# Turned values and squares in other buffers, and the slot attention's four lists in another order

### Which function is being tuned?

```python
def step(carry, xs):
    Sk, Sv = carry
    q_t, k_t, v_t, w_t, g_t, b_t = xs
    gt = jnp.exp(g_t)
    bw = b_t[:, :, None] * w_t
    Sk = Sk * gt[:, :, None, :] + k_t[..., :, None] * bw[:, :, None, :]
    Sv = Sv * gt[..., None] + bw[..., None] * v_t[:, :, None, :]
    s = jnp.einsum('bhd,bhdm->bhm', q_t, Sk) * SCALE
    a = jax.nn.softmax(s, axis=-1)
    o_t = jnp.einsum('bhm,bhmd->bhd', a, Sv)
    return ((Sk, Sv), o_t)
```

### What does the change do?

The multiset of operations stays the same. Two destinations change: the turned values, scaled by c4, go to WTa and WTb, no longer to columns 1536:2048 of GWVa and GWVb, and the squares of the outputs go to CAa and CAb, no longer to columns 0:512 of QKa and QKb. All four lists are put in another order, with waits to match. TensorE's list of a pair now holds work of pairs n-1, n-2 and n-3 (it held n, n-1 and n-2), so the start of the loop is shifted by one and `pair(16, 2, ...)` is added at its end. Of the diff, the parts on which the text below bears:

```diff
 TensorE
-                        if before:
-                            pe.wait_ge(sigmoid_a_by_act, m * 2 + 2)
-                        for c in range(2):
-                            last = nc.tensor.matmul(PS[2][:, :], WA[:, 3, c, :], XT[:, c, gp * 1024 + 0:gp * 1024 + 0 + 512], start=(c == 0), stop=(c == 1))
+                    if earlier:
+                        pe.wait_ge(values_a_by_act, l + 1)
+                        for e in range(2):
+                            last = nc.tensor.transpose(tile(PS[3][:, 0:256], e), tile(Pa[:, 2, :], e), IDENT[:, :])
+                        last.then_inc(turned_a_by_pe, 1)
+                        pe.wait_ge(level_a_by_dve, l * 6 + 1)
...
+                        if earlier:
+                            pe.wait_ge(sigmoid_a_by_act, m * 2)
...
+                            last = nc.tensor.matmul(PS[2][:, :], WA[:, 3, c, :], XT[:, c, gq * 1024 + 0:gq * 1024 + 0 + 512], start=(c == 0), stop=(c == 1))
...
-                        pe.wait_ge(weights_b_by_dve, l * 7 + 7)
...
-                                last = nc.tensor.matmul(PS[6 + r][:, j * 64:j * 64 + 64], tile(GWVb[:, 1536:2048], j)[64 * r:64 * r + 64, :], part(QKb[64 * r:64 * r + 64, 512:768], j), start=True, stop=True)
...
+                        pe.wait_ge(weights_b_by_dve, o * 7 + 7)
...
+                                last = nc.tensor.matmul(PS[6 + r][:, j * 64:j * 64 + 64], tile(WTb[:, :], j)[64 * r:64 * r + 64, :], part(QKb[64 * r:64 * r + 64, 512:768], j), start=True, stop=True)
...
-                            last = nc.tensor.matmul(PS[4][:, j:j + 1], tile(QKb[:, 0:512], j), ones[:, 0:1], start=True, stop=True)
+                            last = nc.tensor.matmul(PS[4][:, j:j + 1], tile(CAb[:, :], j), ones[:, 0:1], start=True, stop=True)
...
 at the end of its list
+                        nc.tensor.matmul(PS[2][:, :], WFG[:, 128:256], G1T[:, gq * 1024 + 0:gq * 1024 + 0 + 512], start=True, stop=True).then_inc(gated_a_by_pe, 1)
...
+                        pe.wait_ge(turned_a_by_act, m * 6 + 2)
+                        for j in range(4):
+                            last = nc.tensor.transpose(tile(PS[3], j), tile(GWVa[:, 1536:2048], j), IDENT[:, :])
+                        last.then_inc(turned_a_by_pe, 1)
+                        pe.wait_ge(masked_a_by_pool, m * 7 + 3)
+                        for j in range(4):
+                            last = nc.tensor.matmul(PS[0 + j // 2][:, (j % 2) * 192:(j % 2) * 192 + 192], tile(WTa[:, :], j), AAa[:, j, :], start=True, stop=True)
+                        last.then_inc(slots_a_by_pe, 1)
 ScalarE
-                            last = nc.scalar.activation(tile(GWVb[:, 1536:2048], j), tile(PS[7], j), ACT.Copy, scale=c4b[:, j:j + 1])
+                            last = nc.scalar.activation(tile(WTb[:, :], j), tile(PS[7], j), ACT.Copy, scale=c4b[:, j:j + 1])
...
-                            act.wait_ge(read_b_by_pe, l * 2 + 1)
-                        nc.scalar.activation(forward(GWVb[:, 1024:2048]), forward(CWV[:, :]), ACT.Silu).then_inc(silu_b_by_act, 1)
+                            act.wait_ge(weights_b_by_pe, l)
+                        nc.scalar.activation(forward(GWVb[:, 1024:2048]), forward(CWV[:, :]), ACT.Silu).then_inc(silu_b_by_act, 1)
...
-                        nc.scalar.activation(by_part(QKb[:, 0:512]), PSA[:, 6:8, 0:256].rearrange("p r (j t) -> p r j t", j=4), ACT.Square).then_inc(onorm_b_by_act, 1)
+                        nc.scalar.activation(by_part(CAb[:, :]), PSA[:, 6:8, 0:256].rearrange("p r (j t) -> p r j t", j=4), ACT.Square).then_inc(onorm_b_by_act, 1)
 all four engines
                 pair(16, 1, within=False, before=False)
+                pair(16, 2, within=False, before=False, earlier=False)
```

More of the change, by code:

```diff
@@ L1059, in pair @@
                     m = n - 1
+                    l = n - 2
+                    o = n - 3
                     gq = (gp - 1) % 4
+                    gr = (gp - 2) % 4
                     hq = h if gp >= 1 else h - 1
-                    l = n - 2
-                    if before:
[L1064 to L1099, removed]
@@ L1124, in pair @@
                         last.then_inc(weights_b_by_pe, 1)
-                    if within:
-                        if gp == 0:
-                            pe.wait_ge(proj_v_dma, h * 16 + 16)
+                    if earlier:
[4 more added lines that the diff above has]
+                        pe.wait_ge(level_a_by_dve, l * 6 + 1)
+                        for e in range(2):
+                            last = nc.tensor.matmul(tile(PS[0][:, 0:256], e), tile(LTa[:, 1, :], e), tile(AMa[:, 1, :], e), start=True, stop=True)
+                        last.then_inc(slots_a_by_pe, 1)
@@ L1130, in pair @@
                         last.then_inc(projected_a_by_pe, 1)
+                    if earlier:
+                        for e in range(2):
+                            last = nc.tensor.transpose(tile(PS[1][:, 0:256], e), tile(Pa[:, 1, :], e), IDENT[:, :])
+                        last.then_inc(turned_a_by_pe, 1)
                     if before:
-                        pe.wait_ge(turned_a_by_act, m * 6 + 4)
-                        pe.wait_ge(masked_a_by_pool, m * 7 + 4)
+                        if earlier:
+                            pe.wait_ge(turned_a_by_act, m * 6 - 3)
+                        if gq == 0:
+                            pe.wait_ge(proj_v_dma, hq * 16 + 16)
+                        for c in range(2):
+                            last = nc.tensor.matmul(PS[3][:, :], WA[:, 2, c, :], XT[:, c, gq * 1024 + 0:gq * 1024 + 0 + 512], start=(c == 0), stop=(c == 1))
+                        last.then_inc(projected_a_by_pe, 1)
@@ L1140, in pair @@
                         last.then_inc(slots_a_by_pe, 1)
-                    if earlier:
-                        pe.wait_ge(weights_b_by_dve, l * 7 + 7)
[L1143 to L1146, removed]
-                                last = nc.tensor.matmul(PS[6 + r][:, j * 64:j * 64 + 64], tile(GWVb[:, 1536:2048], j)[64 * r:64 * r + 64, :], part(QKb[64 * r:64 * r + 64, 512:768], j), start=True, stop=True)
[L1148 to L1151, removed]
+                        pe.wait_ge(conv_b_by_dve, l * 9 + 9)
+                        pe.wait_ge(silu_b_by_act, l * 4 + 2)
                         for j in range(4):
@@ L1154, in pair @@
                         last.then_inc(turned_b_by_pe, 1)
-                    if earlier:
-                        pe.wait_ge(onorm_b_by_act, l * 1 + 1)
-                        for j in range(4):
-                            last = nc.tensor.matmul(PS[4][:, j:j + 1], tile(QKb[:, 0:512], j), ones[:, 0:1], start=True, stop=True)
[L1159 to L1162, removed]
+                        pe.wait_ge(level_a_by_dve, l * 6 + 3)
+                        pe.wait_ge(packed_a_by_act, l * 12 + 11)
                         for e in range(2):
@@ L1169, in pair @@
                         last.then_inc(turned_a_by_pe, 1)
-                    if earlier:
[L1171 to L1177, removed]
+                    if eldest:
+                        pe.wait_ge(weights_b_by_dve, o * 7 + 7)
+                        if earlier:
+                            pe.wait_ge(sigmoid_b_by_act, o * 2 + 3)
+                        for j in range(4):
+                            for r in range(2):
+                                last = nc.tensor.matmul(PS[6 + r][:, j * 64:j * 64 + 64], tile(WTb[:, :], j)[64 * r:64 * r + 64, :], part(QKb[64 * r:64 * r + 64, 512:768], j), start=True, stop=True)
+                        last.then_inc(read_b_by_pe, 1)
+                    if earlier:
+                        pe.wait_ge(turned_a_by_act, l * 6 + 6)
+                        pe.wait_ge(masked_a_by_pool, l * 7 + 7)
                         for e in range(2):
@@ L1183, in pair @@
                         last.then_inc(slots_a_by_pe, 1)
-                        pe.wait_ge(silu_b_by_act, m * 4 + 4)
+                    if eldest:
+                        pe.wait_ge(onorm_b_by_act, o + 1)
+                        for j in range(4):
+                            last = nc.tensor.matmul(PS[4][:, j:j + 1], tile(CAb[:, :], j), ones[:, 0:1], start=True, stop=True)
+                        last.then_inc(read_b_by_pe, 1)
+                    if before:
+                        if earlier:
+                            pe.wait_ge(level_a_by_dve, m * 6 - 1)
+                        if gq == 0:
+                            pe.wait_ge(proj_k_dma, hq * 16 + 16)
+                        for c in range(2):
+                            last = nc.tensor.matmul(PS[0][:, :], WA[:, 1, c, :], XT[:, c, gq * 1024 + 0:gq * 1024 + 0 + 512], start=(c == 0), stop=(c == 1))
+                        last.then_inc(projected_a_by_pe, 1)
+                    if earlier:
+                        if before:
+                            pe.wait_ge(conv_a_by_dve, l * 9 + 12)
+                        pe.wait_ge(sum_a_by_pool, l * 6 + 6)
+                        for j in range(4):
```

(155 more changed lines are left out.)

903 lines of the change are left out of this document (431 added, 472 removed).

### Where does the old version spend its time?

The page is one execution under the profiler, slowest core; times in us unless marked ns, Lnnn a source line. Parts: engine busy times, 40 slices in busy tenths (PEclk is TensorE's granted clock), DMA queues, the critical chain, the costliest instruction groups (busy, mean ns, idle before and its releaser), DMA issues. The chain is left out here.

```text
span 6001.7 us, 127562 instructions
## 1 busy us (share of the span) xinstructions
PE 5266.7 (88%) x45094; PEld 3848.1 (64%) x45094; DVE 4135.5 (69%) x8896; ACT 3627.7 (60%) x9698; POOL 2278.1 (38%) x3253
## 2 busy tenths in 40 slices
PE   7888888888888888888888888869799999999999
PEld 4666566666666666666665666658686676768766
DVE  4777777777777777777777777758696227878633
ACT  4666666666666666666666666647484243446423
POOL 2444444444444444444444444427412330001332
PEclk9888889888888888888888888979899999999999
DMA  6300000000000000000000000000101237101124
GB/s 195 101 2 6 4 5 6 2 7 5 3 6 2 7 5 2 7 3 4 6 2 7 5 3 6 2 24 20 30 2 56 69 108 247 58 20 30 71 80 155
DMA packets 178447, 205.42 MB, mean 34 GB/s; under 512 B 28699, under 2 KB 165788, under 8 KB 177184
## 3 DMA queue, kind: packets, MB, share of 16 engines
q1 hardware_dynamic: 161984, 159.47, 8.6%
q0 software_dynamic: 12960, 34.63, 1.6%
q10 hardware_dynamic: 2880, 3.10, 0.2%
HBM read 158.34 MB, written 114.16 MB: 45 GB/s over the span
## 5 line engine op out<-in xcount | busy, mean ns | idle before, releaser
L1761 ACT ACTIVATE gsa_gwva<-gsa_cwv 128x512 f32<-128x512 f32 x64 | 40.3, 629 | 438.7 <-PE PSA L1286 438.7
L1670 ACT ACTIVATE gsa_gwvb<-gsa_cwv 128x512 f32<-128x512 f32 x64 | 40.3, 629 | 429.9 <-PE PSA L1147 429.9
L1110 PE MATMUL PSA<-XT,gsa_wa 128*128 128x512 f32 x256 | 161.7, 766 | 125.1 <-ACT gsa_sga L1661 116.3
L1251 PE MATMUL PSA<-XT,gsa_wa 128*128 128x512 f32 x256 | 164.2, 776 | 116.3 <-ACT gsa_sgb L1747 116.3
L1900 POOL TENSOR_TENSOR gsa_qkb<-gsa_qkb,gsa_tmpb 128x256 f32<-128x256 f32 x64 | 46.5, 726 | 515.8 <-DVE gsa_tmpb L1561 515.8
L1860 POOL TENSOR_TENSOR gsa_qka<-gsa_qka,gsa_tmpa 128x256 f32<-128x256 f32 x64 | 46.5, 726 | 505.7 <-DVE gsa_tmpa L1440 505.7
L1312 PE MATMUL PSA<-gsa_wo,gsa_sga 128*128 128x256 f32 x512 | 221.7, 612 | 4.4 <-POOL gsa_wo L1906 4.3
L1173 PE MATMUL PSA<-gsa_wo,gsa_sgb 128*128 128x256 f32 x512 | 215.6, 598 | 0.0
L471 ACT ACTIVATE sl<-PSA 128x512 f32<-128x512 f32 x58 | 34.6, 597 | 253.8 <-PE PSA L172 249.2
L1312 PEld LDWEIGHTS PSA<-gsa_wo,gsa_sga 128*128 128x128 f32 x512 | 158.5, 324 | 40.7 <-POOL gsa_wo L1906 7.3
L1173 PEld LDWEIGHTS PSA<-gsa_wo,gsa_sgb 128*128 128x128 f32 x512 | 155.9, 318 | 32.6
(11 more groups left out here) (842 smaller groups left out, 19377.8 us busy)
## 6 DMA issues: line engine op xcount, KB each, us to landing
pairs<-in_blank SPq DMA_DIRECT2D x2, 35904.0 KB, 124.8
ffn0b_XS<-pairs SPq DMA_DIRECT2D x71, 132.0 KB
ffn1b_XS<-pairs SPq DMA_DIRECT2D x71, 132.0 KB
gsa_wa<-in_w_heads SPq DMA_DIRECT2D x64, 128.0 KB, 2.1
X<-in_x SPq DMA_DIRECT2D x8, 512.0 KB, 7.2
mlstm_CX<-in_ctx SPq DMA_DIRECT2D x32, 128.0 KB, 2.1
ffn0b_WGU<-results SPq DMA_DIRECT2D x8, 512.0 KB, 5.3
ffn0b_WD<-results SPq DMA_DIRECT2D x8, 512.0 KB, 6.2
```

What stands on the lines that cost most here:

```text
L1110: last = nc.tensor.matmul(PS[2][:, :], WA[:, 3, c, :], XT[:, c, gp * 1024 + 0:gp * 1024 + 0 + 512], start=(c == 0), stop=(c == 1))
L1251: last = nc.tensor.matmul(PS[6][:, :], WA[:, 3, c, :], XT[:, c, gp * 1024 + 512:gp * 1024 + 512 + 512], start=(c == 0), stop=(c == 1))
```

### How long did it take before?

| | |
|---|---|
| time, median of 3 runs | 6000.15 us (5993.71 to 6004.21) |
| profiled execution, own time | 6003.63 us |
| its span | 6001.7 us |
| TensorE busy | 5266.7 us (88%) |
| VectorE busy | 4135.5 us (69%) |
| ScalarE busy | 3627.7 us (60%) |
| GpSimd busy | 2278.1 us (38%) |

### What was predicted before the run?

The prediction took TensorE's waits to bound the slot attention, about 3,900 of 6,000 us. 325 us of waits removed, less about 25 us net for new waits, gave 300 us saved: 5700 us, range 5470 to 5940.

### Did it help?

Run time went down by 13.6%.

The changed kernel takes 5181.4 us (median of four runs, 5176.96 to 5183.55) against 5996.93 us before: a ratio of 0.864, 95% interval 0.8625 to 0.8655, or 815.5 us less.

A forecast was written before the change was run, and what follows sets the result against it.

The forecast's parts named there:

- TensorE's own waits: In the slot attention, TensorE is busiest, 855.65 us in 1,000; nothing but its waits keeps it from a shorter time.
- four waits: TensorE's waits for the gate's tanh and last silu, once per pair of groups each: 119.0 us in 1,000, 464 us in all.
- the cause named for the silu: ScalarE stands up to 7.9 us for the read matmuls, since a silu overwrites the buffer of their turned values.
- the gate matmuls: Moved to the end of the list before, leaving about eight matmul groups before the projection that waits for their tanh.
- about 70% of the four waits: Share of TensorE's 464 us of waits for tanh and silu expected to go: 325 us.
- The step that failed is the clock: Granted clock fell to 0.57 for 6 us after a gap; fewer gaps give some back, with no size of its own.
- 25 us lost: New waits exceed the clock given back and the shorter waits for VectorE by about 25 us.
- The way to a slower kernel: Waits merely move; turned values' copy behind slot matmuls adds 1.8 us per half of 64 pairs, 236 us: 6236 us; slower 0.16.

### Why was the prediction wrong?

The main cause of the 815 us: the new buffers and the new order take away TensorE's short repeated waits for ScalarE, and that pays twice, once as idle time and once as clock. Over the same 63 pairs TensorE's idle time fell by 387.1 us and its busy time by 397.9 us, the granted clock going from 0.89 to 1.00. That the clock is a cost and not a mark of slack was shown by filling the gaps of the old kernel with useless transposes: with more work and the same waits in its lists it ran at 1.00 and took 5677.8 us, 316 us less than the old kernel beside it (5994.2 us).

| kernel | time, us | idle, us | busy, us | clock |
|---|---|---|---|---|
| before | 5996.9 | 551.8 | 3243.5 | 0.89 |
| new buffers alone | 5690.0 | 504.9 | 2985.1 | 0.97 |
| new buffers, and the square behind the second silu | 5661.8 | 413.9 | 3058.9 | 0.95 |
| tanh earlier, old buffers | 5661.8 | 364.0 | 3105.9 | 0.92 |
| old kernel, gaps filled | 5677.8 | 191.1 | 3295.6, with the filling | 1.00 |
| new buffers, square and tanh | 5442.0 | 227.4 | 3034.6 | 0.96 |
| the change | 5181.4 | 164.8 | 2845.5 | 1.00 |

(Idle and busy are TensorE's, from the first to the last projection of w for group a.)

Point by point:

- The prediction held that nothing but TensorE's own waits stood between it and a shorter time. That was half right. The waits did bound the slot attention, as every kernel that shortened them got faster; but half of what there was to gain was busy time at a low clock.
- It saw four waits, two for the gate's tanh and two for the last silu of a pair's groups, and held that they would loosen. They went, but the cause named for the silu was half of it. ScalarE did wait up to 7.9 us for the read matmuls, because a silu overwrites the buffer of the turned values. Yet with other buffers alone the waits for the silu fell only from 58.1 to 44.9 us in 1,000: the last silu also stood behind the square, which waits for the same matmuls. They went when the square was moved behind it too. For the tanh the prediction named the gate matmuls, which the change issues earlier on TensorE; that was not run alone. With the old buffers and only the tanh three places earlier on ScalarE the kernel took 5661.8 us; with buffers, square and tanh together 5442.0 us.
- It let about 70% of the four waits go, 325 us. All of them went, 449.4 us over the 63 pairs, and with them 90.3 us of the read matmuls' waits for VectorE. The new waits for VectorE and for GpSimd's masks took 135.1 us, the output projection's wait for GpSimd rose from 4.3 to 20.9 us, and the net was 387.1 us.
- The step that failed is the clock. The prediction saw it at 0.57 behind a gap, but gave it no size of its own: together with shorter waits for VectorE it was set against new waits, and all of this was counted as 25 us lost. The busy time that came back with the clock was 397.9 us, as much as the waits. The row to size it from was there: a mean clock of 0.89 means that about a fifth of the time ran at the lower level, half speed, and 11% of the 3,795 us of the stretch is an estimate of 417 us.
- The way to a slower kernel, a new wait behind the copy of the turned values, did not appear. The waits that every pair has now are for VectorE and GpSimd, 0.6 us at most from 1,000 to 2,000 us.

The page "TensorE: Matmul & The Clock Gate" of the Trainium skill, in the section "A second HAM failure mode: psum-queue depth-cycling", tells of a kernel in which short idle moments between groups of matmuls let the clock swing between its two levels, which cost throughput. The traces agree: gaps of 1.9 us or less from 1,000 to 2,000 us, a granted clock of 0.57 over the 6 us behind a gap of 1.73 us, and 316 us back when the gaps were filled. The page "Perfetto Trace Analysis" of the Trainium skill, under Optimization Strategy, says that a gap that repeats on the engine that should be full can mean too little buffer space. That agrees in part: the new buffers alone brought 5690.0 us, but the waits for the silu went only with the square moved as well, and those for the tanh went by order alone.

Open: what exactly sends the clock down. It does not follow the sum of idle time: with the new buffers alone it was 0.97 at 504.9 us idle, and with the square moved as well 0.95 at 413.9 us (over the whole program the four runs of the first had 0.955 to 0.969, those of the second 0.954 to 0.956). Nor does it follow the length of a gap alone: with the new buffers alone both projections that wait for the tanh stood behind gaps of 1.9 us, and one took 716 ns, the other 618. The last 252 us of the stretch, from a clock of 0.96 to 1.00 and with the read matmuls' wait gone, were read from two traces and not isolated by a run.

Two engines are nearly full in the changed kernel: over the 63 pairs VectorE is busy 2900.0 of 3010.3 us (96%) and TensorE 2845.5 (95%), where VectorE had 2805.1 of 3795.3 us (74%) before. Which of them bounds it now was not tested.

### What carries over to other kernels?

When TensorE bounds a stage and its mean granted clock is below 1.00, give the clock a term of its own, beside the idle time: the stretch times what the clock lacks (417 us here, against 397.9 us of busy time that came back). Whether it is real is tested cheaply by filling the gaps with matmuls that nobody reads; if the kernel gets faster, remove the gaps. To remove them, look at what the engine that releases TensorE was waiting for: here ScalarE stood for matmuls that still read a buffer it was about to overwrite, and again for a square of their outputs, and ran a needed tanh three places too late.

### What did the runs show of the hardware?

- Useless work on TensorE made the kernel faster: 56 more transposes in each pair, about 437 us of them by estimate, and 316 us less time, at a clock of 1.00 in place of 0.89.
- In the kernel before, from 1,000 to 2,000 us, TensorE stood 1.9 us at most at a time and was busy 86% of the time, and its mean clock was 0.89. The output projection, a few matmul groups behind one of the gaps, took 610 ns in place of 382 ns; the projection right behind the gap for the tanh 766 ns, and 619 ns with that gap cut to 0.4 us.
- Less idle time can go with a lower clock: 504.9 us idle at 0.97, and 413.9 us idle at 0.95, in the traces of two kernels that differ in the place of one ScalarE instruction in each half.
- Equal gaps need not cost the same: behind gaps of 1.9 us in one and the same kernel, the one with the new buffers alone, the same kind of projection took 716 ns in group a and 618 ns in group b.
